# Loads and stores of four images in one transfer instead of two, in a spectral block on one core

## The diff under test

Pairs 2 to 29 of a batch are taken two at a time: one load of four images (1 MB), and in all batches but the last one store of four. The semaphore of such a transfer is that of its second pair (`behind_pair`). Pairs 0, 1, 30 and 31, and the stores of the last batch, go as before (pairs 0, 30 and 31 by single images). The next batch's loads, issued behind each store before, are now issued behind each second one, and two stores must be done where one had to be.

```diff
+        def whole(q):
+            return 2 <= q < PAIRS - 2
+
+        def behind_pair(q):
+            return q + 1 if whole(q) and q % 2 == 0 else q
+
         def loaded(n):
-            return load_first[n // 2] if n % 2 == 0 and n // 2 in HALVED else load_done[n // 2]
+            return load_first[n // 2] if n % 2 == 0 and n // 2 in HALVED else load_done[behind_pair(n // 2)]
...
                 if q in HALVED:
                     load_images(nb, 2 * q, 2 * q + 1, load_first[q])
                     load_images(nb, 2 * q + 1, 2 * q + 2, load_done[q])
+                elif whole(q):
+                    if q % 2 == 0:
+                        load_images(nb, 2 * q, 2 * q + 4, load_done[q + 1])
                 else:
                     load_images(nb, 2 * q, 2 * q + 2, load_done[q])
 
             def reload(nb, q):
+                if whole(q) and q % 2 == 1:
+                    return
+                last = behind_pair(q)
                 before, times = (q - SPARE // 2, nb) if q >= SPARE // 2 else (q - SPARE // 2 + PAIRS, nb - 1)
                 if times:
                     if before in HALVED:
                         sp.wait_ge(store_first[before], 16 * times)
-                    sp.wait_ge(store_done[before], 16 * times)
+                    for done in sorted({behind_pair(before), behind_pair(before + last - q)}):
+                        sp.wait_ge(store_done[done], 16 * times)
                 else:
-                    sp.wait_ge(y_kept, 32 * (nb - 1) + q + 1)
-                    sp.wait_ge(squared, 64 * (nb - 1) + 2 * q + 2)
+                    sp.wait_ge(y_kept, 32 * (nb - 1) + last + 1)
+                    sp.wait_ge(squared, 64 * (nb - 1) + 2 * last + 2)
                 load(nb, q)
 
             def store(b, q):
                 if q in HALVED:
                     store_images(b, 2 * q, 2 * q + 1, store_first[q])
                     store_images(b, 2 * q + 1, 2 * q + 2, store_done[q])
+                elif whole(q) and b < B - 1:
+                    if q % 2 == 1:
+                        store_images(b, 2 * q - 2, 2 * q + 2, store_done[q])
                 else:
                     store_images(b, 2 * q, 2 * q + 2, store_done[q])
...
                 for q in range(PAIRS):
                     store(b, q)
-                    if more and 0 < q <= PAIRS - SPARE // 2:
-                        reload(b + 1, SPARE // 2 + q - 1)
+                    if more and q % 2 == 1 and SPARE // 2 <= q + 1 < PAIRS:
+                        reload(b + 1, q + 1)
+                        reload(b + 1, q + 2)
...
             for q in range(PAIRS):
-                sp.wait_ge(store_done[q], 16 * B)
+                sp.wait_ge(store_done[q], 16 if whole(q) and q % 2 == 0 else 16 * B)
```

## The computation

```python
def tno_forward(x, ...):                      # x: (4, 64, 256, 256), here _gn(x)
    xa = x.reshape(B * C, 1, H, W)
    xa_n = _inorm(xa, norm1_w, norm1_b)
    k = _spec_conv(xa_n, kw1, kw2, (64, 64))  # 8 + 8 by 8 modes
    q = _spec_conv(xa_n, qw1, qw2, (64, 64))
    v = _spec_conv(xa_n, vw1, vw2, (H, W))
    dprod = softmax(einsum('batd,basd->bats', q, k) * sqrt(64 * 64))
    att = einsum('bats,basd->batd', dprod, v).reshape(B * C, 1, H, W)
    att = _inorm(att, an_w, an_b) + xa
    att_n = _inorm(att, norm2_w, norm2_b)
    mix = _spec_conv(att_n, mix_w1, mix_w2, (H, W), bias=mix_bias)   # 32 + 32 by 32 modes
    skip = einsum('bihw,oi->bohw', att_n, mix_skip_w) + mix_skip_b
    mixed = _inorm(mix + skip, mix_norm_w, mix_norm_b)
    return (_inorm(mixed, mon_w, mon_b) + att).reshape(B, C, H, W)

x = x + tno_forward(_gn(x), ...)
```

## Baseline

| | |
|---|---|
| time, median of 3 | 620.66 us (620.26 to 620.79) |
| profiled execution | 619.44 us, its span 617.3 us |
| TensorE busy | 578.8 us, 94% of the span |
| VectorE, ScalarE, GpSimd busy | 77%, 56%, 51% |
| moved by DMA | 136.34 MB, mean 221 GB/s |
| 0 to 60 us (loads of the first batch) | TensorE 58.95 us, DMA share 0.96, 336 GB/s |
| 100 to 200 us (outputs of the first batch) | TensorE 96.41 us, DMA share 0.85, 284 GB/s |
| 400 to 510 us (outputs of the third batch) | TensorE 108.04 us, DMA share 0.88, 288 GB/s |
| 545 to 617.3 us (outputs of the last batch) | TensorE 51.91 us, DMA share 0.62, 233 GB/s |

### Profiler output for the unedited kernel

The page is one execution under the profiler, slowest core; times in us unless marked ns, Lnnn a source line. Parts: engine busy times, 40 slices in busy tenths (PEclk is TensorE's granted clock), DMA queues, the critical chain, the costliest instruction groups (busy, mean ns, idle before and its releaser), DMA issues. The chain is left out here.

```text
span 617.3 us, 14108 instructions
## 1 busy us (share of the span) xinstructions
PE 578.8 (94%) x5360; PEld 497.1 (81%) x5360; DVE 475.4 (77%) x976; ACT 344.3 (56%) x792; POOL 314.9 (51%) x291
## 2 busy tenths in 40 slices
PE   9999997999999999899999999889999999977985
PEld 9999766889998966789899876679999996655864
DVE  4666787878777779778777688787877778877886
ACT  5777455566665534665566535466556653553441
POOL 0270036939762003993975002595785400489992
PEclk9999999999999999899999999999999999997999
DMA  8997000889999900299899850069999970014687
GB/s 323 335 385 264 1 2 2 269 289 328 342 317 310 316 15 1 79 334 333 295 321 305 315 206 1 2 232 311 293 326 325 297 266 0 3 62 172 252 312 295
DMA packets 72354, 136.34 MB, mean 221 GB/s; under 512 B 5920, under 2 KB 6560, under 8 KB 72288
## 3 DMA queue, kind: packets, MB, share of 16 engines
q1 hardware_dynamic: 72288, 135.44, 64.3%
HBM read 68.32 MB, written 67.11 MB: 219 GB/s over the span
## 5 line engine op out<-in xcount | busy, mean ns | idle before, releaser
L881 POOL TENSOR_TENSOR X<-X,ALPHA 128x1024 f32<-128x1024 f32 (+1 forms) x131 | 233.3, 1812 | 49.2 <-DVE IM L1178 33.7
L388 PEld LDWEIGHTS psY<-FWD,X 128*128 128x128 f32 x2048 | 234.9, 193 | 15.0 <-issue 14.9
L388 PE MATMUL psY<-FWD,X 128*128 128x128 f32 x2048 | 246.1, 279 | 0.0
L946 DVE TENSOR_TENSOR X<-X,psO 128x1024 f32<-128x1024 f32 (+1 forms) x140 | 155.7, 1128 | 64.5 <-PE psO L454 61.4
L982 DVE TENSOR_REDUCE QP<-SQ 128x32 f32<-128x512 f32 x256 | 162.1, 679 | 36.0 <-ACT SQ L613 35.5
L454 PE MATMUL psO<-INVW,T 64*128 64x256 f32 x1024 | 142.5, 400 | 18.6 <-DVE X L946 15.0
L613 ACT ACTIVATE SQ<-X 128x512 f32<-128x512 f32 x256 | 146.4, 622 | 4.0 <-DMA X<-in_x 2.1
L454 PEld LDWEIGHTS psO<-INVW,T 64*128 64x128 f32 x1024 | 97.2, 191 | 35.1 <-issue 13.7
L641 ACT ACTIVATE T<-psT,BIA,SCL 128x256 f32<-128x256 f32 x128 | 65.2, 559 | 105.4 <-PE psT L439 100.0
L860 POOL TENSOR_TENSOR POW<-POW,OMEGA 128x256 f32<-128x256 f32 x32 | 23.2, 737 | 168.8 <-ACT POW L623 168.8
L605 ACT ACTIVATE Y<-psY 128x260 f32<-128x260 f32 x128 | 49.8, 389 | 65.8 <-PE psY L388 65.5
(11 more groups left out here) (206 smaller groups left out, 460.0 us busy)
## 6 DMA issues: line engine op xcount, KB each, us to landing
X<-in_x SPq DMA_DIRECT2D x116, 512.0 KB, 5.5
out<-X SPq DMA_DIRECT2D x116, 512.0 KB, 5.3
X<-in_x SPq DMA_DIRECT2D x24, 256.0 KB, 4.5
out<-X SPq DMA_DIRECT2D x24, 256.0 KB, 2.3
INVH<-t_inv_h SPq DMA_DIRECT2D x1, 256.0 KB, 9.3
LW<-in_low_w SPq DMA_DIRECT2D x1, 204.0 KB, 6.3
GWT<-t_w SPq DMA_DIRECT2D x1, 192.0 KB, 10.0
FWD<-t_fwd SPq DMA_DIRECT2D x1, 128.0 KB, 2.0
```

What stands on the lines that cost most here:

```text
L388: last = mm(psY[p % 2][:, (2 * i + c) * 128:(2 * i + c + 1) * 128], image(nb, 2 * p + i)[:, a, c * 128:(c + 1) * 128], FWD[:, a, :], start ...
L881: P.tensor_tensor(v, v, al, MUL).then_inc(x_scaled, n)
L946: return V.tensor_tensor(out, a, b, op)
```

## A guess before measuring

The prediction took TensorE to bound the kernel where the change acts, busy 108.0 of 110 us. It summed 620.66 + 0 to 0.5 = 620.8 us, range 619.4 to 623.5.

## On the chip

New time over old: 1.0020, so close to no change.

| | before | after |
|---|---|---|
| median of 20 | 620.47 us (619.13 to 621.61) | 621.40 us (620.84 to 623.18) |
| ratio | | 1.0020, 95% interval 1.0012 to 1.0028 |
| profiled execution, its span | 619.44 us, 617.3 us | 621.67 us, 619.7 us |

The change costs about 1 us: 0.93 us between the medians, 1.7 us between the fastest runs, and 1.2 us by the ratio of 1.0020. (The table before the prediction has the 3 first runs of the kernel before; this one has all 20.)

A forecast was written before the change was run, and what follows sets the result against it.

The forecast's parts named there:

- waits of the SyncE queue are off the path: Whole run: loads wait 144 us for stores in the SyncE queue, but nothing waits for those loads; removing most gains 0 us.
- the later and larger loads of batches 2 to 4 fit: Near the first batch's end: store and load need 9.6 us of 11.0 us; the last pairs 6.9 of 8.1 us.
- the rival of 640 us: Three batches with reloads: traffic 1 us late stalls TensorE in 40 or so steps, some 640 us; slower overall 0.23.
- no gain in bandwidth: Whole run: a gain would need loads or stores on the path, and none are seen; chance of faster 0.10.
- One stall of up to 0.5 us: At the very start: pair 2 comes together with pair 3, which can cost one stall of up to 0.5 us.

## Afterwards

### Why the prediction was right, and which term was too small

The forecast was 620.8 us, range 619.4 to 623.5, and 621.4 us was measured. As a cost it was 0 to 0.5 us on a base of 620.66 us; the cost measured is 0.93 us between the medians of 20, about twice its upper end. That the two times lie only 0.6 us apart is in part luck: the base, a median of 3, stood 0.19 us above that of 20.

**The main cause.** The change makes the kernel some 1 to 1.5 us slower because in the first 30 us TensorE runs just behind the loads, and a pair that is loaded together with the next one is usable only when both have landed. In the changed kernel's trace the loads of pairs 2 and 3 and of pairs 12 and 13 land 1.4 us (9.6 for 8.2 us) and 1.6 us (29.1 for 27.5 us) later than pairs 2 and 12 did alone, and TensorE is set back by 0.86 and 0.67 us; the first batch's stage ends 1.56 us later. With the first batch's loads alone put back to pairs the ratio to the kernel before is 1.0001 (0.9991 to 1.0011), with only those loads made coarse it is 1.0011 (1.0002 to 1.0020), and for the change it is 1.0020 (1.0012 to 1.0028). How the delay comes together differs from one execution to the next. The table has the starts of ScalarE's first and last copy of a pair's spectra in the first batch, one profiled execution each; late means behind the spacing of the kernel before, in us; the ratio is that of the times to the kernel before:

| loads of the first batch; rest as in the change if not said | pair 0's copy | pair 1 late | pair 2 late | pairs 3 to 14 late | last copy | ratio |
|---|---|---|---|---|---|---|
| kernel before | 7.28 | | | | 65.79 | |
| the change | 7.01 | 0.30 | 0.86 | 0.67 | 67.34 | 1.0020 |
| coarse, in the kernel before | 6.87 | 0.75 | 1.25 | 0 | 67.38 | 1.0011 |
| pairs 2 and 3 alone | 6.79 | 0.74 | 0.06 | 2.43 | 68.53 | 1.0019 |
| pairs 12 and 13 alone | 7.30 | 0.15 | 1.74 | 0 | 67.70 | 1.0022 |
| tables queued later | 6.88 | 0.62 | 0.96 | 0 | 66.97 | 1.0011 |
| pairs 2 to 13 alone | 6.89 | 0.08 | 0 | 0.81 | 66.30 | 1.0002 |
| all pairs alone | 8.61 | 0.99 | 0 | 0 | 68.11 | 1.0001 |

The late start in the last row is the last section's matter. Pair 1, loaded alone in every kernel, is part of it: in the five with a 1 MB load among the next three it landed at 7.0 to 7.3 us, in the other three at 6.6 to 6.8 us. So a coarse load may also hold up the transfer queued ahead of it; no run tests that by itself.

**Held: waits of the SyncE queue are off the path.** The prediction gave nothing for the 144 us in which loads waited for stores. They fell to 5.9 us, and from batch to batch the kernel takes 148.1 to 148.2 us as before, to 0.02 us. No engine waited for those loads, so none gained. (The forecast said that only ScalarE is held by a load, for 2.1 us. GpSimd is held too, for 26.2 us by a small table at the start; that wait is 26.4 us with the change.)

**Held: the later and larger loads of batches 2 to 4 fit.** The prediction allowed 9.6 us for a 1 MB store and a 1 MB load where 11.0 us were there. At the end of the first batch the load of pairs 28 and 29 is issued at 197.3 us and lands 8.4 us later, at 205.7 us, 8.8 us behind the output ahead of it and 2.2 us ahead of its use at 207.9 us; image 60 lands at 209.7 us, 2.0 us ahead of the transforms of pairs 30 and 31 at 211.7 us. The tightest is image 62: it lands at 212.7 us, 0.9 us ahead of pair 31's turn at some 213.6 us. Had this sum come out the other way, 40 or so steps would have stalled, and that was the rival of 640 us. It did not happen.

**Held: no gain in bandwidth.** None was counted. The Trainium skill, "DMA: Bandwidth & Descriptors", "Rules for kernel authors", asks for 1 MiB and more per DMA for maximal bandwidth, and a reader of that rule would expect the coarse transfers to be faster. No run here shows that: between 32 and 40 us, loads alone with the queue never empty, the kernel moves 386 GB/s with 512 KB transfers and 387 GB/s with 1 MB ones. With several transfers outstanding, the size of one did not matter here. (The 288 and 287 GB/s between 400 and 510 us say nothing on it, for there TensorE sets the pace.)

**Too small: the start.** "One stall of up to 0.5 us" at pair 2, a figure given without a row behind it, was the term that failed. The delay is 0.86 us in the changed kernel's trace and 0.96 to 1.74 us in three others with the same load. And there is a second place that the prediction did not look at, pair 12, where 17 small tables are mixed into the loads and the pair had 0.3 us to spare. It could have been seen in the trace of before: a pair landed at 27.5 us and was used at 27.8 us. That the DMA engines are busy for 0.96 of the first 60 us was the hint. The two are not even two costs: with the stall at pair 2 taken away, TensorE only came later at pairs 10 and 12 (by 1.16 and 1.08 us), and the ratio stayed 1.0019; with the first batch alone coarse it had lost enough by pair 2 that pair 12 was in time, and its last copy is at 67.38 us all the same. What counts is when the last tight transfer lands.

**What does not explain it.** In the two traces the last batch differs by 0.8 us (102.7 and 103.5 us from the scaling of its weights to the end). Over the other kernels that stretch is 102.3 to 103.5 us, with 102.6 us where all coarse stores and reloads were kept and only the first batch's loads put back, so it varies without them. It goes with the granted clock: between 545 and 612 us that is 0.97, 0.95 and 0.97 in the three traces with the shortest end (102.3, 102.4 and 102.6 us) and 0.90 in the changed kernel's, with 0.92 in that of the kernel before and in the other three.

**What stays open.** The fastest runs are 1.7 us apart and the medians 0.93 us; the trace's 1.56 us is one execution's. The medians of the single parts have intervals of 0.1% on either side, so whether the first batch's loads are all of the loss or most of it is settled only to about 0.6 us.

### What to carry to other kernels

A transfer that is made larger moves the first use of its data back to the landing of its last byte: look for the places where data are used right as they land (the start, and wherever small transfers stand in the same queue), and keep those fine. Where landings had 0.9 us or more to spare, merging transfers changed nothing here, neither by fewer issues nor by rate. And before a stall is removed, look for the next transfer with little to spare behind it, since it may take the whole gain back.

### What the hardware showed beside that

In one execution the start cost 2.3 us without any stall behind the first image. With the first batch's loads by pairs and all else as in the change, TensorE's first transform had to wait for image 0 for 0.84 us. Windows of 2 us of TensorE in that run (busy, matmuls, granted clock, DMA share, GB/s):

```profile
6.00:8.00 2.00, 2.00 (x12) 1.00 1.03 385
8.00:10.00 2.00, 2.00 (x11) 1.00 1.04 394
10.00:12.00 2.00, 2.00 (x18) 1.00 1.05 398
```

And in the kernel before, where no such wait is recorded:

```profile
6.00:8.00 2.00, 2.00 (x17) 1.00 1.00 366
8.00:10.00 2.00, 2.00 (x21) 1.00 1.04 390
```

It makes 11 or 12 matmuls of one shape in 2 us where the other makes 17 to 21, and reaches the full pace only behind 10 us; the second copy of spectra starts at 11.39 us instead of 9.07 us. The counts change there: from 5 to 7 matmuls in 1 us ahead of it, 12 behind it. The Trainium skill, "TensorE: Matmul & The Clock Gate", "Part 1: The HAM clock gate", says that an idle array starts at 1.2 GHz, half of full speed, until it has been kept busy; the halved counts agree with it.

That the wait of 0.84 us put the rise of the clock off is not shown. In the changed kernel TensorE waited 0.51 us at the same place, yet its first record of the clock is at 5.5 us and its first copy, at 7.01 us, is ahead of the 7.28 us of the kernel before. What is shown is how much the start differs between executions: the second copy starts between 8.76 and 11.39 us in the eight traces, and image 0, the first load of every one of these kernels and the same in all, took from 2.5 to 3.5 us to land.
